# Second graph layer over tiles of the nodes that chose each expert, in place of all nodes

## The edit

The first aggregation also makes, through a product with the identity, the count rows of each node (the row of AT of that destination), and stores them with the inverse degree and the four gates as 5,184-byte rows in a DRAM tensor `counts`. A ranking by prefix sums gives every (node, choice) pair a slot, so that each expert has whole tiles of 128 slots; the node numbers are scattered to `chosen_ids` and read back. X goes to the output tensor ahead of the experts.

For each expert the first layer runs over ten node tiles in natural order (rows h = relu(...)), with 24 matmuls of 512 columns a tile; h is kept as GH, GL and written to DRAM (`hidden`). The second layer then loops over that expert's tiles of chosen nodes, a number read at run time: count rows are gathered and transposed back (10 transposes), GH and GL are aggregated with them (20 matmuls), the own rows of h are gathered and transposed (4), the sum is scaled and transposed (4), both are multiplied by the weights (24 matmuls), and the result is scatter-added to the output tensor in DRAM. After the last tile X is read back and normalised as a whole; before, eight of its ten tiles had their statistics made inside the loop. GTILES, the most tiles there can be, is 23.

```diff
+GSEL = 2
+GTILES = (GSEL * N + GE * P) // P
+AROW = NP + 16
+INV, COEF = NP, NP + 1
+ROWS = N + P
+K2 = 2 * KD
+W2_AFTER = {4: (0,), 5: (1,), 6: (2, 3), 7: (4, 5), 8: (6, 7)}
...
+            sp.wait_ge(S["ar_made"], i + 1)
+            sp.dma_start(counts[i * P:(i + 1) * P, :], astage[i % 2][:, :]).then_inc(t_out[i % 2], 16)
+        sp.wait_ge(S["gs_put"], 16 * NT * GSEL)
+        sp.dma_start(gs[:, :, :], chosen_ids.rearrange("(t p) c -> p t c", p=P)).then_inc(S["gs_in"], 16)
+
+        for e in range(GE):
+            for i in range(NT):
+                sp.wait_ge(S["t_done"], e * NT + i + 1)
+                sp.dma_start(hidden[i * P:(i + 1) * P, :], tr[i % 2][:, :]).then_inc(t_out[i % 2], 16)
+                if i == 0:
+                    if e == 0:
+                        for t in t_out:
+                            sp.wait_ge(t, 16 * NT // 2)
+                        sp.wait_ge(S["ag_pe"], NT)
+                    else:
+                        s, _ = tiles_of(sp, e)
+                        sp.wait_ge(S["pr_pe"], s)
+                    second_weights(e)
+                    if e > 0:
+                        wait_first(sp, "ep_read", s + 1)
+                        row_bias(b2, e, 1, "b2_in")
+            sp.wait_ge(S["l1_pe"], (e + 1) * NT)
+            if e + 1 < GE:
+                first_weights(e + 1)
+                row_bias(b1, e + 1, 0, "b1_in")
...
+        made = tiles_made(sp)
+        for name in ("cv_h", "cv_d", "meta_ok"):
+            sp.wait_ge(S[name], made + 1)
+        wait_first(sp, "y2_added", made * 16 + 16)
+        for t0 in range(0, NT - 1, X_TILES):
+            sp.dma_start(X[:, t0:t0 + X_TILES, :],
+                         out[t0 * P:(t0 + X_TILES) * P, :].rearrange("(t p) d -> p t d", p=P)).then_inc(x_in[t0 // X_TILES], 16)
+        sp.wait_ge(S["x_zero"], 2)
+        sp.dma_start(X[0:LAST, NT - 1, :], out[(NT - 1) * P:N, :]).then_inc(x_in[-1], 16)
...
-            for i in range(NT):
-                pool.wait_ge(S["e_gated"], e * NT + i + 3)
-                pool.tensor_tensor(X[:, i, :], X[:, i, :], t1[i % 2][:, :], ALU.add).then_inc(S["e_done"], 1)
...
+        def row_counts():
+
+            pool.indirect_dma_start(
+                out=arow[:, :], out_offset=None, in_=counts,
+                in_offset=bass.IndirectOffsetOnAxis(ap=idx[0][:, 0:1], axis=0)).then_inc(S["ar_in"], 16)
...
+        def add_chosen(g, taken):
+
+            wait_first(pool, "ep_done", g + 1)
+            take(2, g)
+            wait_first(pool, "g_idx", taken)
+            pool.indirect_dma_start(
+                out=out, out_offset=bass.IndirectOffsetOnAxis(ap=idx[2][:, 0:1], axis=0),
+                in_=yg[:, :], in_offset=None, compute_op=ALU.add).then_inc(S["y2_added"], 16)
+
+        def chosen_tile(g, taken):
+
+            wait_first(pool, "owt_pe", g + 1)
+            take(1, g)
+            wait_first(pool, "g_idx", taken)
+            pool.indirect_dma_start(
+                out=own[:, :], out_offset=None, in_=hidden,
+                in_offset=bass.IndirectOffsetOnAxis(ap=idx[1][:, 0:1], axis=0)).then_inc(S["ow_in"], 16)
+            pool.wait_ge(S["cv_pe"], g + 1)
+            wait_first(pool, "meta_ok", g + 1)
+            take(0, g + 1)
+            wait_first(pool, "g_idx", taken + 1)
+            row_counts()
+
+        count = tile_counter(pool, "pool_chosen")
+        for e in range(GE):
+            for t in t_out:
+                pool.wait_ge(t, (e + 2) * 16 * NT // 2)
+            _, n = tiles_of(pool, e)
+            g = tiles_before(pool, count, e)
+            chosen_tile(g, g * 3 + 2)
+            pool.reg_add(count, count, 1)
+            with pool.If(n > 1):
+                with pool.Fori(1, n):
+                    g = pool.snap(count, min_val=e + 1, max_val=GTILES - GE + e)
+                    chosen_tile(g, g * 3 + 1)
+                    add_chosen(g - 1, g * 3 + 3)
+                    pool.reg_add(count, count, 1)
+            g = tiles_before(pool, count, e + 1)
+            add_chosen(g - 1, g * 3 + 1)
...
+        def rows_high(u):
+
+            if u >= 2:
+                act.wait_ge(S["l1_pe"], u - 1)
+            i = u % NT
+            act.wait_ge(S["ag_done"], i + 1)
+            act.activation(hs[i % 2][0][:, :, :], XT[:, :, cols(i)], ACT.Copy)
+            act.activation(hs[i % 2][2][:, :, :], AXT[:, :, cols(i)], ACT.Copy).then_inc(S["hs_h"], 1)
+
+        def counts_high(g):
+            act.wait_ge(S["cv_pe"], g + 1)
+            for bank, a, n in counts_banks()[0:2]:
+                last = act.activation(conv[:, a:a + n, :], bank.rearrange("p (a n) -> p a n", n=P), ACT.Copy)
+            last.then_inc(S["cv_h"], 1)
...
+        def chosen_tile(g, first):
+
+            act.wait_ge(S["ag2_pe"], g + 1)
+            act.wait_ge(S["meta_ok"], g + 1)
+            act.activation(agr[:, :], B[2][:, :], ACT.Copy, scale=metas[0][:, 0:1]).then_inc(S["ag2_s"], 1)
+            act.wait_ge(S["owt_pe"], g + 2)
+            act.activation(owt[0][:, :, :], bank4(4), ACT.Relu).then_inc(S["owt_h"], 1)
+            act.wait_ge(S["agt_pe"], g + 1)
+            act.activation(agt[0][:, :, :], bank4(3), ACT.Copy).then_inc(S["agt_h"], 1)
+            counts_high(g + 1)
...
+        def counts_rest(g):
+
+            dve.wait_ge(S["cv_pe"], g + 1)
+            for bank, a, n in counts_banks()[2:3]:
+                dve.tensor_copy(conv[:, a:a + n, :], bank.rearrange("p (a n) -> p a n", n=P)).then_inc(S["cv_d"], 1)
+            with dve.If(long > 0):
+                dve.wait_ge(S["cv_h"], g + 1)
+                dve.wait_ge(S["cv_d"], g + 1)
+                for bank, a, n in counts_banks():
+                    last = rest(conv_low[:, a:a + n, :], bank.rearrange("p (a n) -> p a n", n=P), conv[:, a:a + n, :])
+                last.then_inc(S["cv_l"], 1)
+
+        def epilogue(g, e):
+
+            dve.wait_ge(S["pr_pe"], g + 1)
+            dve.wait_ge(S["y2_added"], g * 16 + 16)
+            dve.wait_ge(S["b2_in"], 16 * (e + 1))
+            dve.tensor_tensor(yg[:, :], B[0][:, :], b2[:, :], ALU.add).then_inc(S["ep_read"], 1)
+            dve.wait_ge(S["ep_read"], g + 2)
+            dve.wait_ge(S["g_chain"], g + 1)
+            dve.tensor_scalar(yg[:, :], yg[:, :], 0.0, metas[1][:, 1 + e:2 + e], ALU.max, ALU.mult).then_inc(S["ep_done"], 1)
...
             for i in range(NT):
...
+                u = e * NT + i
+                dve.wait_ge(S["l1_pe"], u + 1)
+                if i == 0:
+                    dve.wait_ge(S["b1_in"], 16 * (e + 1))
+                if u >= 2:
+                    dve.wait_ge(t_out[i % 2], 16 * ((NT + u) // 2))
+                    dve.wait_ge(S["gh_done"], u - 1)
+                dve.tensor_tensor(tr[i % 2][:, :], B[2 - i % 2][:, :], b1[:, :], ALU.add).then_inc(S["t_done"], 1)
+                if u + 2 < GE * NT:
+                    rows_low(u + 2)
+                dve.wait_ge(S["gh_done"], u + 1)
+                dve.scalar_tensor_tensor(GL[:, i, :], tr[i % 2][:, :], 0.0, GH[:, i, :].bitcast(F32),
+                                         op0=ALU.max, op1=ALU.subtract).then_inc(S["gl_done"], 1)
+                if e > 0 and i == 0:
+                    epilogue(tiles_before(dve, count, e) - 1, e - 1)
+                for k in W2_AFTER.get(i, ()):
+                    w2_low(e, k)
...
+            def chosen_tile(g, first):
+
+                dve.wait_ge(S["owt_h"], g + 1)
+                dve.scalar_tensor_tensor(owt[1][:, :, :], bank4(4), 0.0, owt[0][:, :, :].bitcast(F32),
+                                         op0=ALU.max, op1=ALU.subtract).then_inc(S["owt_l"], 1)
+                if not first:
+                    epilogue(g - 1, e)
+                dve.wait_ge(S["agt_h"], g + 1)
+                rest(agt[1][:, :, :], bank4(3), agt[0][:, :, :]).then_inc(S["agt_l"], 1)
+                counts_rest(g + 1)
+                if first and e == 0:
+                    pass
                 else:
...
+                    dve.wait_ge(S["ep_done"], g)
+                dve.tensor_copy(metas[1][:, :], metas[0][:, :]).then_inc(S["g_chain"], 1)
+                dve.wait_ge(S["g_chain"], g + 1)
+                dve.wait_ge(S["ag2_s"], g + 2)
+                dve.wait_ge(S["ar_in"], g * 16 + 32)
+                dve.tensor_copy(metas[0][:, :], arow[:, INV:AROW]).then_inc(S["meta_ok"], 1)
...
+        def count_rows(i):
+
+            def one(counts, a, stop):
+                bank, a0, _ = next(b for b in counts_banks() if b[1] <= a < b[1] + b[2])
+                return pe.matmul(bank[:, cols(a - a0)], counts[:, a, :], ident_r[:, :],
+                                 start=counts is not aconv_low and a == a0, stop=stop, skip_group_check=True)
+            pe.wait_ge(S["conv_done"], i + 1)
+            if i >= 1:
+                pe.wait_ge(S["ar_h"], i)
+                pe.wait_ge(S["ar_d"], i)
             for a in range(NT - 1):
-                products(conv[i % 2], (high, low), a, False)
+                one(aconv[i % 2], a, False)
```

(301 more changed lines are left out.)

434 lines of the change are left out of this document (188 added, 246 removed).

## The computation

```python
gates = jax.nn.softmax(x @ gate_W + gate_b, axis=-1)
top_v, top_i = jax.lax.top_k(gates, TOP_K)            # TOP_K = 2 of 4 experts
def sage_conv(h, W_l, b_l, W_r):
    aggr = jax.ops.segment_sum(h[src], dst, num_segments=n) * inv_deg
    return aggr @ W_l + b_l + h @ W_r
expert_outs = []
for e in range(NUM_EXPERTS):
    h = x
    for l in range(LAYERS):                            # LAYERS = 2
        h = jax.nn.relu(sage_conv(h, Wl[e, l], bl[e, l], Wr[e, l]))
    expert_outs.append(h)
sel = jnp.take_along_axis(jnp.stack(expert_outs, axis=1), top_i[:, :, None], axis=1)
out = jnp.sum(sel * top_v[:, :, None], axis=1)
...
x = x + gnn(layernorm(x)) + mix(layernorm(x))
x = x + ffn(layernorm(x))
```

## Where the time went without the edit

| | |
|---|---|
| median of three runs | 1505.69 us (1504.4 to 1509.22) |
| the profiled execution's own time | 1508.23 us |
| its span in the profile | 1506.5 us |
| PE busy | 1422.7 us (94%) |
| DVE busy | 793.6 us (53%) |
| ACT busy | 534.6 us (35%) |
| POOL busy | 193.9 us (13%) |
| first aggregation | 286.4 to 351.8 us |
| the four experts' two layers | 351.8 to 983.8 us |
| feed-forward part, with its layer norm | from 983.8 us |

### Its profile

One profiled execution on the slowest core, in us unless ns is written; L12 is line 12 of the kernel. 1 busy time (PEld: TensorE's weight loads), 2 busy tenths in 40 slices (PEclk: granted clock), 3 DMA queues, 4 the chain that ended last, 5 costly groups with the idle time before them and its releaser, 6 DMA issues.

```text
span 1506.5 us, 22032 instructions
## 1 busy us (share of the span) xinstructions
PE 1422.7 (94%) x6639; PEld 1129.0 (75%) x6640; DVE 793.6 (53%) x1916; ACT 534.6 (35%) x908; POOL 193.9 (13%) x185
## 2 busy tenths in 40 slices
PE   5799999999999999999999999978899999999995
PEld 5354445788978897889888988857677888788784
DVE  5897775314444654465435643556545445446552
ACT  2122223134543454336433553232134234224431
POOL 3300003000001100110011001120361111111111
PEclk8799996999999999999999999989999999999998
DMA  9400000113120111011020210061676335435622
GB/s 355 147 1 1 0 29 0 57 47 100 57 74 1 57 56 60 12 41 45 28 73 7 74 33 0 0 233 36 193 210 202 57 67 145 110 57 154 182 50 35
DMA packets 62486, 116.18 MB, mean 77 GB/s; under 512 B 4220, under 2 KB 15848, under 8 KB 62436
## 3 DMA queue, kind: packets, MB, share of 16 engines
q1 hardware_dynamic: 53428, 95.83, 19.6%
q0 software_dynamic: 9008, 19.74, 7.2%
HBM read 75.52 MB, written 40.04 MB: 77 GB/s over the span
## 4 chain that ended last, share of the span: by engine, by line
PE 42%; issue 42%; POOL 5%; DVE 5%; DMA 3%; ACT 1%; DVEq 0%; SPq 0%; POOLq 0%; ACTq 0%
PE B L1601 17%; PE B L1308 13%; POOL X L542 3%; PE B L1441 3%; PE B L1547 3%; PE B L1352 2%; DMA xg<-slots 2%; POOL slots L583 1%; PE B L1584 1%; DMA out_rows<-y,y_tok 1%; PE B L1643 1%; DVE lg L932 1%; PE B L1457 1%; DMA X<-in_x 1%; POOL out_rows L574 1%
## 5 line engine op out<-in xcount | busy, mean ns | idle before, releaser
L1522 PE MATMUL B<-WR,hsH 128*128 x640 | 202.2, 397 | 1.2 <-DVE hsL L1056 1.2
L1441 PE MATMUL B<-GH,conv 128*128 128x512 f32 x400 | 156.3, 391 | 0.0
L1441 PE MATMUL B<-GL,conv 128*128 128x512 f32 x400 | 155.9, 390 | 0.0
L1601 PE MATMUL B<-GUWH,xtH 128*128 (+1 forms) x344 | 145.5, 423 | 0.8 <-DVE xtL L1147 0.8
L1522 PEld LDWEIGHTS B<-WR,hsH 128*128 128x128 f32 x640 | 118.3, 188 | 33.0 <-DVE hsL L1056 7.0
L1511 PE MATMUL B<-slabXH,slabWH 128*128 128x416 f32 (+1 forms) x384 | 135.7, 353 | 3.4 <-DVE slabXL L1056 2.2
L1601 PE MATMUL B<-GUWL,xtH 128*128 (+1 forms) x344 | 136.7, 397 | 0.0
L1601 PE MATMUL B<-GUWH,xtL 128*128 (+1 forms) x344 | 136.6, 397 | 0.0
L1511 PE MATMUL B<-slabXL,slabWH 128*128 128x416 f32 (+1 forms) x384 | 135.7, 353 | 0.0
L1511 PE MATMUL B<-slabXH,slabWL 128*128 128x416 f32 (+1 forms) x384 | 135.3, 352 | 0.0
L542 POOL TENSOR_TENSOR X<-X,t 128x512 f32<-128x512 f32 x40 | 54.5, 1364 | 584.5 <-DVE t L1134 584.5
(11 more groups left out here) (301 smaller groups left out, 2725.1 us busy)
## 6 DMA issues: line engine op xcount, KB each, us to landing
raw<-in_L_ffn_expert_gate_up SPq DMA_DIRECT2D x16, 1024.0 KB, 5.2
xg<-slots SPq DMA_DIRECT2D x44, 264.0 KB, 2.7
slots<-fill SPq DMA_DIRECT2D x5, 2112.0 KB
W<-in_L_gnn_Wl SPq DMA_DIRECT2D x8, 1024.0 KB, 5.3
W<-in_L_gnn_Wr SPq DMA_DIRECT2D x8, 1024.0 KB, 6.4
raw<-in_L_ffn_expert_down SPq DMA_DIRECT2D x8, 1024.0 KB, 5.8
graw<-gt SPq DMA_DIRECT2D x32, 208.0 KB, 2.4
graw<-gt SPq DMA_DIRECT2D x16, 209.0 KB, 7.0
```

The costliest lines, as they stand in the source:

```text
L1441: last = pe.matmul(bank, counts[:, a, :], part[:, a, :], start=False if started else True, stop=stop and part is parts[-1], skip_group_che ...
L1522: last = pe.matmul(bank, a, b, start=k == 0 and m == 0, stop=k == KD - 1 and m == 2)
L1601: last = pe.matmul(bank, rows[a][:, k, :], weights[b](k), start=k == 0 and n == 0, stop=k == KD - 1 and n == 2)
```

## Expected

Taken as bound by the matmul engine: the expert stage falls from 632.0 to about 503 us, 129 less; minus 16 ahead and 13 behind, 100 less; 10 us allowed for small waits gives 1415 us, range 1385 to 1455.

## Measured

Change in run time: -6.4%.

The changed kernel takes 1409.97 us (median of four runs, 1408.46 to 1411.64) where the kernel before takes 1507.45 us (four runs beside it): a ratio of 0.9356, 95% interval 0.9334 to 0.9377, or 97.5 us less. The profiled executions have spans of 1506.5 and 1408.2 us, 98.3 us apart.

What follows compares the result with a forecast made beforehand.

Steps and rivals of the forecast that it cites:

- The stage is bound by matmuls: Four experts: 632.0 us for 2912 matmuls, so removed matmuls are removed time if the new gathers and copies stay behind them.
- 1906 matmuls take 423 us: Four experts, both layers: 960 first-layer and 946 second-layer matmuls (about 21.5 tiles) at 0.222 us, about 423 us.
- Transposes take 0.155 us each, 60 us: Second layer's chosen tiles: 18 added transposes of 128 x 128 each, at 0.155 us, 60 us on the matmul engine.
- 20 us for the seams between experts: First tile of each expert: own rows gathered after the last row tile is written; 5 us per expert, 20 us.
- 16 us ahead of the stage: Before the experts: a later start and 100 short count-row matmuls replacing as many with ones give back 16 us.
- 13 us behind the stage: Before the router: last scatter-add lands, 2.5 MB of X read back, all ten tiles normalised; about 13 us given back.
- 10 us more for small waits in the tile chain: Per-tile chain in the second layer: an allowance of 10 us for small waits, taken off the gain.
- The sum of the terms: Whole kernel: 129 us gained in the stage, less 16 and 13 given back, makes 100 us less.
- The strongest way to the other side: Second layer: tiles unable to overlap, 21.5 at 26 us instead of 12.5, add 290 us, near 1700 us; slower: 0.05.

## Review

### Why the prediction was right

It said 1415 us, range 1385 to 1455; 1409.97 us were measured. **The main cause of the measured outcome: 21 tiles of chosen nodes in place of 40 node tiles in the second layer of a stage that is bound by the matmul engine.** The stage of the four experts fell from 631.6 to 513.1 us. With all nodes taken as chosen, and so 40 tiles, the same new kernel took 1693.8 us, slower than the 1507 us before; with only the first choice of each node, 11 tiles, it took 1295.0 us. Between 11, 21 and 40 tiles the stage costs 12.35 and 12.5 us for each tile. The new structure is not itself a gain: a tile costs 12.3 us with its transposes, where 44 matmuls at the 0.229 us of before are 10.1 us.

Step by step:

- *The stage is bound by matmuls, and the gathers and copies of a tile hide behind the next one.* Right. A steady tile is 12.3 us at full clock, PE idle for 0.15 us of it; 12.5 us were assumed. It does not hold at the first tile of each expert, as below.
- *1906 matmuls take 423 us.* With 21 tiles there are 960 + 924 = 1884. In a timeline of the first layer they start 0.227 us apart (0.222 assumed): 427 us.
- *Transposes take 0.155 us each, 60 us.* A little too dear: 12.31 us less 44 matmuls at 0.227 us leaves 2.3 us for 18 transposes, 0.13 us each, 49 us in 21 tiles. The 0.155 us was busy time by count, in which each group's last result is counted to its end: in a steady tile ten transposes in a row are busy for 1.25 us, but the next matmul starts 1.01 us after the first of them.
- *20 us for the seams between experts.* This is the term that was mis-sized. 513.1 less 427 and 49 leaves 37 us, nearly twice the 20. The waits for own rows at the four first tiles are 21.2 us, because the chain is not one read of 2.7 us but a write, its semaphore, a copy of the index, a gather: 10 us from the write's issue to the first transpose (526.37 to 536.42). And each of the three long waits is paid again, as PE goes on at half clock (granted 0.50) for 6.2, 5.5 and 4.4 us. The rest are small waits elsewhere, and half clock for 3.3 us at the start of the stage and as long again behind a wait of 2.5 us for the first count rows. With own rows read from a tensor written long before (which alters the output), the kernel took 1382.89 us, 27 us less: that is the price of the dependence. With only the 2 MB of weights moved out of its way it took 1407.74 us, no measurable gain: the three long waits fell to 4.1 to 4.3 us, others grew, and the half clock behind lasted 6.4 to 6.8 us.
- *16 us ahead of the stage.* Too much: 6.6 us. The later start is 4.4 us, and the aggregation with its count rows 67.6 us instead of 65.4; 100 products with the identity replaced 100 with ones at nearly the same price (14.1 and 11.7 us busy).
- *13 us behind the stage, for the last scatter-add, the read-back of X and all statistics.* Right: 14.5 us. The chain that ended last shows them in a row, two scatter-adds, because the last tile's result waits until the tile before has been added, then the read of X, then statistics (start us, us, what):

```profile
867.61 4.63 DMA out_rows<-yg,idxY
872.26 0.70 DVE yg L1268
872.99 0.50 DVE yg L1271
873.98 0.56 issue
874.76 4.72 DMA out_rows<-yg,idxY
...
880.51 8.58 DMA X<-out_rows
889.11 2.48 DVE stats L978 x4
```

- *10 us more for small waits in the tile chain.* They are 0.15 us in a steady tile, 3 us in 21. The allowance answered to nothing that was there: without it the forecast would have been 1406 us, 4 us too low, and with it 1415 us is 5 us too high.

The sum of the terms was 100 us of gain, 98.3 us are in the trace. The mechanism was right; that the sum comes so close is luck: the seams, the matmuls and the stretch behind the stage (17, 4 and 1.5 us too cheap) stand against the transposes and the stretch ahead of the stage (11 and 9 us too dear). The strongest way to the other side, 26 us a tile for want of overlap, did not come: a steady tile takes 12.3 us.

### What to carry to other kernels

In a stage where the matmul engine is busy all the time, price a selection by matmuls per tile times tiles, and add to it the transposes that undo the gather: here 12.3 us against 10.1, so by the price of a tile alone selection pays only while the chosen tiles are fewer than about four fifths of all. With what the new kernel pays besides (seams, the stretches ahead and behind) the line is lower: 97.5 us of gain at 12.35 us a tile are eight tiles more than 21, an estimate of 29 in 40 for this kernel. Then look for places where a gather reads what was just written: each costs a full round trip, here 10 us from the write's issue to first use, and the idle engine pays a second time at half clock. Holding back other traffic did not buy the round trip off; a source written earlier did, 27 us. Work that can stand between write and gather may do the same; no run here shows it.

### What the runs showed of the hardware

- A gather of 128 rows issued by GpSimd took 3.6 us to land for 2,048-byte rows, 4.5 us for 5,184-byte rows, and a scatter-add of 2,048-byte rows 4.8 us (medians):

```profile
arow<-counts,idxA POOLq DMA_INDIRECT x22, 4.5
own<-hidden,idxO POOLq DMA_INDIRECT x21, 3.6
out_rows<-yg,idxY POOLq DMA_INDIRECT x21, 4.8
```

- Transfers of SyncE and GpSimd share their engines: at the first tile of an expert, where own rows are gathered while 2 MB of weights are loaded, 401 GB/s were moved in all, and with the weights held back the waits for the gather fell from between 6.2 and 7.7 us to between 4.1 and 4.3 us. The Trainium skill, "DMA: Bandwidth & Descriptors", section "Issuing engines are not separate DMA queues", says that transfers run on the same 16 engines and interleave whichever engine issued them; the runs agree.
- Transposes follow the clock as matmuls do: a transpose of own rows lasts 273 ns at the median and up to 475 ns where the granted clock is 0.50, a matmul of 512 columns 389 ns and up to 776 ns.
- Scatters of 128 short rows (64 bytes each) that GpSimd issued one after another stood 1.26 us apart; in the kernel with all four experts, which has 40 of them and not 20, the matmul engine stopped once for 27.2 us.
